# A linear-attention layer's output bias: from GpSimd additions to a product in PSUM

## What was changed

GpSimd no longer adds `bo` to `y`, and VectorE no longer waits for that. The sums of each group of 128 tokens in `project_out` begin with a product of one contraction row: 128 ones (row 0 of `past`, an upper triangle of ones) with the 256 values of `bo`. The two products with `wo` are added to it.

```diff
                 for i in range(2):
+                    out = ps[:, i * D:(i + 1) * D]
+                    pe.matmul(out, c["past"][0:1, :], bo[0:1, :], start=True, stop=False)
                     for j in range(DT):
-                        mm = pe.matmul(ps[:, i * D:(i + 1) * D], aoT[:, j, (2 * v + i) * P:(2 * v + i + 1) * P],
-                                       w["wo"][:, j, :], start=(j == 0), stop=(j == DT - 1))
+                        mm = pe.matmul(out, aoT[:, j, (2 * v + i) * P:(2 * v + i + 1) * P],
+                                       w["wo"][:, j, :], start=False, stop=(j == DT - 1))
                 aux.fill(mm, ("wo", u, v))
...
-            def bias(u):
-
-                aux.wait_full(pool, ("yt", u, 1))
-                for i in range(NT):
-                    ins = pool.tensor_tensor(y[u % NY][:, i, :], y[u % NY][:, i, :], bo[:], ALU.add)
-                ins.then_inc(biased, 1)
...
-                if now:
-                    bias(t)
...
                 ps = aux.wait_full(dve, ("wo", u, v))
-                dve.wait_ge(biased, u + 1)
```

## The program it belongs to

```python
q, k, v = x @ Wq.T, x @ Wk.T, x @ Wv.T          # 16 heads of 16
phi_q, phi_k = elu(q) + 1, elu(k) + 1
S = S + phi_k[..., :, None] * v[..., None, :]   # per token, causal
z = z + phi_k
out = einsum('bhd,bhde->bhe', phi_q, S) / (sum(phi_q * z) + EPS)
attn = out @ Wo.T + bo                          # the bias in question
x = layernorm(x + attn)
```

## Where the time went without the edit

| | before |
|---|---|
| time, median of 3 runs | 2296.2 us (2296.09 to 2300.0) |
| time of the profiled execution | 2295.09 us |
| its span | 2293.4 us |
| TensorE busy | 1809.8 us (79%) |
| VectorE busy | 1001.1 us (44%) |
| GpSimd busy | 508.5 us (22%) |
| GpSimd's additions of the bias (L1985), first and last start | 1441.4 and 1749.2 us |

### One profiled run, no edit

How to read it: one execution, slowest core, us unless ns; L and a number is a source line. 1 busy time by engine, 2 the same in 40 slices (tenths; PEclk the granted TensorE clock), 3 DMA queues, 4 the chain that set the end, 5 groups by cost and what they waited for, 6 DMA issues and landing times. The chain is left out here.

```text
span 2293.4 us, 40288 instructions
## 1 busy us (share of the span) xinstructions
PE 1809.8 (79%) x13152; PEld 1310.6 (57%) x13152; DVE 1001.1 (44%) x2708; ACT 812.8 (35%) x1701; POOL 508.5 (22%) x612
## 2 busy tenths in 40 slices
PE   7949998989896562899999992688888739999800
PEld 4513333333332552799999992466766639999800
DVE  3447787778782685011111112566775421111055
ACT  3405555556554220233333330444444213333210
POOL 3321111111111366000000004545634220000073
PEclk9959999999997775899999996898988769999955
DMA  5892455365434441899999994353422134320077
GB/s 168 244 153 41 98 110 102 87 115 88 112 47 135 143 124 44 295 346 343 342 344 346 340 338 151 78 94 85 87 56 54 22 112 128 123 63 24 25 161 130
DMA packets 294722, 338.29 MB, mean 148 GB/s; under 512 B 57342, under 2 KB 256180, under 8 KB 292928
## 3 DMA queue, kind: packets, MB, share of 16 engines
q1 hardware_dynamic: 279232, 304.95, 47.4%
q0 software_dynamic: 15360, 31.51, 6.4%
HBM read 252.19 MB, written 85.98 MB: 147 GB/s over the span
## 5 line engine op out<-in xcount | busy, mean ns | idle before, releaser
L1294 ACT ACTIVATE e_hT<-e_ps_h,ew_b 128x128 f32<-128x128 f32 x832 | 237.0, 368 | 498.3 <-PE e_ps_h L1270 498.3
L597 ACT ACTIVATE a_prob<-a_ps 128x1024 f32<-128x1024 f32 (+3 forms) x384 | 301.5, 810 | 290.9 <-PE a_ps L521 289.6
L629 DVE TENSOR_REDUCE a_mpart<-a_ps 128x1 f32<-128x512 f32 (+3 forms) x432 | 271.3, 666 | 47.8 <-PE a_ps L512 28.2
L509 PE MATMUL a_ps<-a_kop,a_qop 96*128 96x512 bf16 (+3 forms) x768 | 249.8, 347 | 48.6 <-DMA a_val<-s_values 28.5
L1270 PE MATMUL e_ps_h<-e_xT,e_w 128*128 128x128 f32 x1984 | 231.7, 275 | 0.0
L1270 PEld LDWEIGHTS e_ps_h<-e_xT,e_w 128*128 128x128 f32 x1984 | 226.6, 192 | 0.1
L1246 PE MATMUL e_ps_y<-e_w,e_hT 128*128 128x256 f32 x992 | 224.0, 379 | 0.0
L509 PEld LDWEIGHTS a_ps<-a_kop,a_qop 96*128 96x128 bf16 x768 | 76.5, 100 | 256.5 <-DVE a_mpart L629 150.9
L1977 POOL DMA_INDIRECT m_ans<-s_answers,k_gidx x96 | 91.5, 953 | 516.2 <-POOLq L2289 482.7
L521 PE MATMUL a_ps<-a_qop,a_kop 98*128 98x512 bf16 (+3 forms) x768 | 187.0, 333 | 17.2 <-issue 13.8
L1312 DVE TENSOR_TENSOR e_ys<-e_ps_y,e_b 128x256 f32<-128x256 f32 x62 | 26.3, 424 | 395.6 <-PE e_ps_y L1246 395.6
(11 more groups left out here) (237 smaller groups left out, 2391.8 us busy)
## 6 DMA issues: line engine op xcount, KB each, us to landing
e_w<-w SPq DMA_DIRECT2D x76, 1024.0 KB, 7.9
ew_w<-w SPq DMA_DIRECT2D x68, 1024.0 KB, 8.7
s_slots<-c_zero SPq DMA_DIRECT2D x13, 1024.0 KB, 8.6
a_qop<-s_qparts SPq DMA_DIRECT2D x192, 64.0 KB, 4.2
a_kop<-s_kparts SPq DMA_DIRECT2D x96, 128.0 KB, 4.6
s_values<-p_vpad SPq DMA_DIRECT2D x32, 256.0 KB, 3.6
a_val<-s_values SPq DMA_DIRECT2D x16, 512.0 KB, 7.6
e_xs<-s_slots SPq DMA_DIRECT2D x64, 128.0 KB, 7.2
```

The lines of the kernel that those rows point to most:

```text
L509: mm = pe.matmul(dst, qop[p][0:KR, q // QT, h0 + h, (q % QT) * P:(q % QT + 1) * P], kop[p][0:KR, h0 + h, k0:k0 + kn], start=True, stop=not ...
L597: act.activation(prob[:, n % 4, 2 * u:2 * u + 2, 0:w], ps_2[u][:, :, 0:w], ACT.Exp, scale=DK ** -0.5).then_inc(exped, 1)
L629: dve.tensor_reduce(dst, src, AX.X, ALU.max).then_inc(maxed, 1)
L1294: act.activation(hT[t][:, f, :], ps_h[t][f // 4][:, f % 4, :], ACT.Gelu, bias=b1[:, e, f:f + 1]).then_inc(gelu_done, 1)
```

## Timing with the edit

Run time went up by 1.6%.

| | before | after |
|---|---|---|
| time, median | 2299.41 us (5 runs) | 2335.15 us (2332.13 to 2336.41, 5 runs) |
| ratio of after to before | | 1.0159, 95% interval 1.0145 to 1.0174 |
| span of the profiled execution | 2293.4 us | 2334.7 us |
| TensorE busy | 1809.8 us | 1855.2 us |
| GpSimd busy | 508.5 us | 484.1 us |

The kernel became slower by 1.59%, about 36 us. That is three times the 12 us forecast, and outside the range.

The account below looks back on a forecast made before the run. TensorE and VectorE were taken to pace the stage in turn; 1.7 less 0.1 us per slot over 8 slots gave about +13 us, trimmed to +12 us: 2308 us, 8 times in 10 between 2300 and 2316.

Parts of the forecast that it names:

- VectorE gets time back and cannot use it: VectorE's sums of answers: removing GpSimd's additions returns 1.31 us per slot, but the loop keeps only some 0.1 us.
- TensorE's idle 1.71 us does not absorb the products: TensorE's wait for VectorE's division, after the output projection: the division moves back with the residual, so 1.71 us absorbs nothing.
- A narrow product costs as much as a full one, 0.43 us: Output projection on TensorE: a one-row product of 256 columns priced like a full one, 0.43 us each, four per unit.
- Eight slots at 1.7 us: Pipelined stage: added products cost 1.7 us per slot, over 8 slots; less 0.1 us each, about +13 us.
- the forecast's sum: Per slot of the stage: 1.7 us for added products less 0.1 us kept from the removal, 1.6 us.

## Looking back

### Why the prediction was wrong in size

The direction was right, the size was not: +12 us forecast, +36 us measured. The main cause is that each bias product contracts one row between products that contract 128 rows, and at each change of that number TensorE does not load the next weights during the product before. With a bias product of 128 rows in the same places the kernel took 2310.71 us, ratio 1.0037, against the changed kernel's 2335.15 us, ratio 1.0159. The difference of 1.22%, some 28 us of the 36 us, is what the change of rows costs. A bias product of 64 rows, run beside the one of 128, cost the same 28 us more (2339.06 us against 2310.71 us).

In what follows a slot is one turn of the pipelined stage, in which 512 tokens pass the output projection in four groups of 128, each with its own bias product; there are eight such slots, and their lengths are taken from one unit's router logits to the next unit's. Two groups fill one PSUM bank.

- **"VectorE gets time back and cannot use it."** The forecast let the loop keep some 0.1 us per slot of the 1.31 us that GpSimd's additions were taken to cost VectorE. Right in kind: with the additions gone and no bias product, the ratio to the kernel before was 0.9983 (0.9967 to 1.0000), 4 us or 0.5 us per slot. In the changed kernel VectorE waits 40.8 us for the output projection, 8.4 us before. The 1.31 us was too high: the four sums took 2.98 us beside the additions and 2.14 us with the additions gone, 0.84 us less. The 1.67 us that the forecast compared with was read later in the slot, where GpSimd was idle for the first 1 us of it. The Trainium skill, "GPSIMD Engine Reference", section "1. Specifications", says that GpSimd shares its SBUF interfaces with VectorE and that they contend when VectorE reads two SBUF inputs; the traces agree, with these three durations of a sum that reads two.
- **"TensorE's idle 1.71 us does not absorb the products."** Right: after the change it still waits 1.67 us there for VectorE's division, which moved back with the residual.
- **"A narrow product costs as much as a full one, 0.43 us."** This is the step that failed. 0.43 us is what a product of 128 rows cost in the experiment. A product of one row or of 64 rows cost 1.69 - 1.29 = 0.40 us more at the full clock: its own passage, and about 0.2 us for a load that nothing hides, once on the way in and once on the way out. For 32 products that is 0.40 x 32 = 13 us, an estimate and an upper one: the changes next to very short products (the routing counts ahead of the second bank) cost less. A rival way to read it, that the load of one row is slow in itself, is refuted by the 64 rows with the same 1.69 us. The Trainium skill, "TensorEngine Tiling (Array Packing)", section "Key Properties", says that a change of the tiling mode drains TensorE; if going from 128 rows to 1 or 64 is such a change, each narrow product pays two drains, and the traces agree with an idle 0.33 us ahead of the weight load at each change inside the output projection and none between its full products.
- **"Eight slots at 1.7 us."** The forecast held the clock at its level of one slot. From the first unit's logits to the last unit's, 337.57 us passed after the change and 308.84 us with 128 rows, 28.7 us more. The 28 products in that stretch account for up to 28 x 0.40 = 11.2 us. Of the 28.7 us, 16.0 us lie in the last two slots, in which the granted clock was 0.64 and 0.54 after the change and 0.84 and 0.72 with 128 rows. Kernels with one and with 64 rows have the same 0.64 and 0.54, and halving the changes gave 0.72 and 0.69. But the kernel before, without any bias product, had 0.73 and 0.74 there, and the one with no bias at all 0.84 and 0.73. So in these slots the lowest levels were seen only with the most stops, and the stops alone do not set the level. What holds the clock down, and how the rest of the 28 us divides between it and the order of waits, stays open.
- **What came out as forecast, in part by luck.** Four more full products per unit cost 1.0037 / 0.9983, some 12.5 us (between 8 and 17 us with both intervals combined, an estimate), or 1.6 us per slot, which is the forecast's sum. The profiles place it elsewhere: from the first unit's logits to the last unit's, a stretch with 28 of the 32 products, the kernel with 128 rows took 308.84 us and the one with no bias 301.44 us, 7.4 us more, at a granted clock of 0.89 against 0.86. Removal -4 us, full products +12.5 us and the changes of rows +28 us make the 36 us.
- One thing the runs leave unexplained: the slot ahead of the first output projection has no bias product and yet lasted 50.4 us after the change and 45.1 us before, at a granted clock of 0.75 against 0.89. The kernel with 128 rows has it too (1514.96 - 1464.49 = 50.5 us), the one with 64 rows less (1510.48 - 1463.04 = 47.4 us), the ones with half the changes and with no bias not (44.9 and 45.0 us). It adds to the profiled spans and is no part of the difference between 128 rows and one.

### What to carry to other kernels

A product with a one-row contraction is not a small product: on this chip it cost 0.83 us (0.43 + 0.40) between full products where one of 128 rows cost 0.43 us, and in the last two slots the granted clock was lower with it than with 128 rows (0.64 and 0.54 against 0.84 and 0.72). When a row has to be added through PSUM, contract the full 128 rows (the row in all partitions, weights of 1/128), or change the number of rows less often: one bias product per bank in place of two brought 11 us back (several narrow products side by side were not run). And before moving work to the engine that sets the pace, ask what the engine it leaves was holding up; here it was worth at most 8 us against some 12.5 us for the cheapest form of the product.

### What the runs showed of the hardware

- In these traces a weight load ran ahead, during the product before, where both products had weights of the same size. Between full products of 256 columns it started some 0.2 us before its product; from 1 or 64 rows to 128 and back it started with it, 0.33 us after the load before had ended. The kernel before shows the same where its scores of 16 rows follow the output projection:

```profile
1605.45 1.60 PEld L1744 LDWEIGHTS m_aux<-w_wo,m_aoT 128*128 128x128 f32 x8
1607.38 0.30 PEld L1700 LDWEIGHTS m_ps_s<-m_strips 16*128 16x128 f32 x6 [0.33 <-issue]
```

  So the stop, though not how much the kernel would lose by it, was there to be read before the change.
- It isn't the rows alone. Where the kernel before goes from weights of 128 columns to weights of 32 columns, at the same 128 rows, load and product start together too, here at 1613.46, 0.11 us after the load before had ended:

```profile
1612.27 1.08 PEld L1710 LDWEIGHTS m_aux<-m_phi,m_state 128*128 128x128 f32 x8
1613.46 0.59 PEld L1718 LDWEIGHTS m_aux<-m_att,m_vpad 128*32 128x32 f32 x24
```

```profile
1613.46 0.75 PE L1718 MATMUL m_aux<-m_att,m_vpad 128*32 128x128 f32 x20
```

- The granted clock in the last two slots was 0.64 and 0.54 with four changes more per bank, 0.72 and 0.69 with two more, 0.84 and 0.72 with none more, and 0.73 and 0.74 in the kernel before, which has none more either. One and 64 rows gave equal clocks. These are single profiles, and the kernel with 64 rows had one run of four at a mean clock of 0.884 (2324.29 us) beside three at 0.873 or 0.874 (about 2340 us).
